# Cross attention on a folded query-key weight product, with a last stage that keeps all rows in SBUF

## The diff under test

The product of a query weight and a key weight is formed once, at the start (`fold_weights`), as are its bias terms. Cross attention then makes two feature matrices per group in place of four, and the scores multiply them by the raw context and by x1 transposed, of which a float32 copy is kept (`x1T_raw`). The value product has two columns more, which hold the per-token bias term of the scores; VectorE uses that term in the shift of the softmax. The value product is made for one source at a time, and the context of the next group is loaded once the scores have read the old one. The weights are loaded and split as before, but for the four query and key weights, which stay unsplit in the staging area. The last stage loads all rows in twelve pieces without buffers to reuse, and ScalarE normalises in place. The semaphores of the first stage are cleared in the second.

```diff
                 if exists(i):
-
-                    need(sp, cT_ready, i)
-                    sp.dma_start(cT_raw[:], d["cT"][:, :, bass.ts(i, GT)]).then_inc(cT_loaded, 16)
 
...
+                    need(sp, cT_ready, i)
+                    need(sp, xscores_done, G * i)
+                    sp.dma_start(cT_raw[:], d["cT"][:, :, bass.ts(i, GT)]).then_inc(cT_loaded, 16)
+                if exists(i - 2):
...
+                split_context(i - 1)
                 for j in range(G):
                     gate_ends(i - 2, j)
...
-                split_context(i)
...
+            def fold_weights():
+
+                pe.wait_ge(wx_loaded, 16)
+                pe.wait_ge(later_loaded, 16 * len(LATER_LOADS))
+                last = None
+                for s, (q, k) in enumerate(((0, 1), (2, 3))):
+                    for m in range(DC):
+                        for c in range(DC):
+                            last = pe.matmul(bank[6 + s][:, m * D:(m + 1) * D], wx_raw[:, q, c, m * P:(m + 1) * P], wx_raw[:, k, c, :],
+                                             start=(c == 0), stop=(c == DC - 1))
+                last.then_inc(folded, 1)
...
             def features(g, k):
 
                 if not exists(g):
                     return
-                kind = (KS, QS, QC, KC)[k]
-                src = cT if k < 2 else x1T
...
-                elif k == 2:
-                    need(pe, x1T_ready, g + 1)
-                    need(pe, feat_act, 2 * g + 1)
-                else:
-                    need(pe, feat_dve, 2 * g + 1)
                 last = None
                 for m in range(DC):
-                    last = split_product(bank[6 + k % 2][:, m * GT:(m + 1) * GT], lambda a, c: wx[:, a, kind, c, m * P:(m + 1) * P],
+                    last = split_product(bank[7 - k][:, m * GT:(m + 1) * GT], lambda a, c: wx[:, a, k, c, m * P:(m + 1) * P],
                                          lambda b, c: src[:, b, c, :], DC)
                 last.then_inc(feat_done, 1)
...
-            def cross_values(g, j):
+            def cross_values(g, j, s):
                 if not exists(g):
                     return
                 tok = slice(j * T, (j + 1) * T)
-                need(pe, (feat_act, feat_dve)[j], 2 * g + 2)
-                split_product(bank[6 + j][:, 0:D], lambda a, c: cT[:, a, c, tok], lambda b, c: wxv[:, b, 0, c, :], DC)
-                split_product(bank[6 + j][:, D:2 * D], lambda a, c: x1T[:, a, c, tok], lambda b, c: wxv[:, b, 1, c, :], DC).then_inc(xv_done, 1)
+                src = x1T if s == 0 else cT
+                if s == 1:
+                    need(pe, (feat_act, feat_dve)[j], g + 1)
+                else:
+                    need(pe, x1T_ready, g + 1)
+                    need(pe, xv_ready, 2 * G * g + j + 1)
+                split_product(bank[6 + j][:, 0:VW], lambda a, c: src[:, a, c, tok], lambda b, c: wxv[:, b, s, c, :], DC).then_inc(xv_done, 1)
...
             def cross_scores(g, j):
                 if not exists(g):
                     return
                 tok = slice(j * T, (j + 1) * T)
                 if j == 0:
-                    need(pe, feat_dve, 2 * g + 2)
-                need(pe, xv_ready, G * g + j + 1)
-                last = None
-                for s, (q, k) in enumerate(((QC, KS), (QS, KC))):
+                    need(pe, feat_act, g + 1)
+                    need(pe, feat_dve, g + 1)
+                need(pe, xv_ready, 2 * G * g + G + j + 1)
+                need(pe, x1T_copied, g + 1)
+                last = None
+                for s, keys in enumerate((cT_raw, x1T_raw)):
                     for c in range(DC):
-                        last = pe.matmul(bank[6 + j][:, s * T:(s + 1) * T], feat[:, q, c, tok], feat[:, k, c, tok],
+                        last = pe.matmul(bank[6 + j][:, s * T:(s + 1) * T], feat[:, s, c, tok], keys[:, c, tok],
                                          start=(c == 0), stop=(c == DC - 1))
                 last.then_inc(xscores_done, 1)
 
...
                     if s == 3:
-                        features(i - 1, 0)
+                        features(i - 1, 1)
                     if s == 4:
                         transpose_out(i, 0)
-                        features(i - 1, 1)
                         transpose_qk(i + 1, 0)
                     if s == 5:
                         project_v(i + 1, 0)
-                        features(i - 1, 3)
+                        cross_values(i - 1, 0, 1)
                     if s == 6:
-                        cross_values(i - 1, 1)
+                        cross_values(i - 1, 0, 0)
+                        cross_values(i - 1, 1, 0)
                         project_qk(i + 1, 1)
                     if s == 7:
                         project_out(i, 0)
@@ -799,11 +845,11 @@
                     if s == 3:
                         transpose_x1(i - 1)
                     if s == 4:
-                        features(i - 1, 2)
+                        features(i - 1, 0)
                     if s == 5:
                         transpose_xn(i - 2, 0)
                         transpose_xn(i - 2, 1)
-                        cross_values(i - 1, 0)
+                        cross_values(i - 1, 1, 1)
...
             def x1T_out(g):
                 if not exists(g):
                     return
-                need(act, xv_done, G * g)
+                need(act, xv_done, 2 * G * g)
+                need(act, xscores_done, G * g)
                 need(act, x1T_done, g + 1)
-                act.activation(x1T[:, 0].rearrange("p c (j t) -> p j c t", j=G), bank[5][:].rearrange("p (j c t) -> p j c t", j=G, c=DC),
-                               ACT.Copy).then_inc(x1T_high, 1)
-
...
-                    return
-                kind = (KS, QS, QC, KC)[k]
...
+            def fold_out():
+
+                act.wait_ge(folded, 1)
+                for s in range(2):
+                    act.activation(wx[:, 0, s].rearrange("p c n -> p (c n)"), bank[6 + s][:], ACT.Copy, scale=XSCALE).then_inc(folded_high, 1)
+                act.wait_ge(fold_columns, 1)
+                act.activation(wxv[:, 0, :, :, D:D + 1].rearrange("p s c o -> p s (c o)"), bank[6][:, 4:8].rearrange("p (s c) -> p s c", s=2),
+                               ACT.Copy, scale=XSCALE).then_inc(columns_high, 1)
...
                     return
                 need(dve, x1T_high, g + 1)
-                for j in range(G):
-                    last = dve.tensor_tensor(x1T[:, 1, :, j * T:(j + 1) * T], bank[5][:, j * D:(j + 1) * D].rearrange("p (c t) -> p c t", c=DC),
-                                             x1T[:, 0, :, j * T:(j + 1) * T].bitcast(F32), ALU.subtract)
-                last.then_inc(x1T_ready, 1)
...
+
+            def fold_low():
+
+                for s in range(2):
+                    dve.wait_ge(folded_high, s + 1)
+                    last = dve.scalar_tensor_tensor(wx[:, 1, s].rearrange("p c n -> p (c n)"), bank[6 + s][:], XSCALE,
+                                                    wx[:, 0, s].rearrange("p c n -> p (c n)").bitcast(F32), ALU.mult, ALU.subtract)
+                last.then_inc(folded_ready, 1)
+                dve.wait_ge(columns_high, 1)
+                dve.tensor_scalar(folded_bias[:].rearrange("p s c -> p (s c)"), bank[6][:, 0:4], XSCALE, None, ALU.mult)
+                dve.tensor_scalar(bxv[:, :, D:D + 1].rearrange("p s o -> p (s o)"), bank[6][:, 8:10], XSCALE, None, ALU.mult).then_inc(columns_ready, 1)
+                dve.scalar_tensor_tensor(wxv[:, 1, :, :, D:D + 1].rearrange("p s c o -> p s (c o)"), bank[6][:, 4:8].rearrange("p (s c) -> p s c", s=2), XSCALE,
+                                         wxv[:, 0, :, :, D:D + 1].rearrange("p s c o -> p s (c o)").bitcast(F32), ALU.mult, ALU.subtract).then_inc(columns_ready, 1)
...
-            def values_out(g, j):
+            def values_out(g, j, s):
                 if not exists(g):
                     return
                 n = G * g + j
                 need(dve, xav_done, n - 1)
-                need(dve, xv_done, n + 1)
-                dve.tensor_tensor(values[:, j], bank[6 + j][:], bxv[:], ALU.add).then_inc(xv_ready, 1)
+                need(dve, xv_done, 2 * G * g + (j + 1 if s == 1 else G + j + 1))
...
-                dve.tensor_scalar(xbias[:, j], xnmax[:, j], float(D) ** -0.5, None, ALU.mult).then_inc(xmax_ready, 1)
+                for s in range(2):
+                    c = values[:, j, s, D:D + 1]
+                    last = dve.tensor_scalar(xbias[:, j, s:s + 1], xnmax[:, j, s:s + 1], c, c, ALU.subtract, ALU.add)
+                last.then_inc(xmax_ready, 1)
...
+        SIZES = (2, 2, 4, 8, 8, 8, 8, 8, 8, 4, 2, 2)
...
+            def normalise(n):
+                at, size = STEPS[n]
+                need(act, shift_ready, n + 1)
+                for b in range(at, at + size):
+                    act.activation(total[:, b], total[:, b], ACT.Identity, scale=rstd[:, b], bias=shift[:, b]).then_inc(res_ready, 1)
+
+            def store(n):
```

(170 more changed lines are left out.)

84 lines of the change are left out of this document (40 added, 44 removed).

## What the kernel has to compute

```python
Q_char = _linear(char_emb, Wq_c, bq_c)
K_sub = _linear(subword_emb, Wk_s, bk_s)
V_sub = _linear(subword_emb, Wv_s, bv_s)
scores = jnp.einsum('bqh,bkh->bqk', Q_char, K_sub) * scale
char2sub = jnp.einsum('bqk,bkh->bqh', jax.nn.softmax(scores, axis=-1), V_sub)
Q_sub = _linear(subword_emb, Wq_s, bq_s)
K_char = _linear(char_emb, Wk_c, bk_c)
V_char = _linear(char_emb, Wv_c, bv_c)
scores2 = jnp.einsum('bqh,bkh->bqk', Q_sub, K_char) * scale
sub2char = jnp.einsum('bqk,bkh->bqh', jax.nn.softmax(scores2, axis=-1), V_char)
...
x = _layernorm(x + ffn(x))
```

## The kernel as it stood

| | us |
|---|---|
| median of three runs | 2097.44 |
| lowest and highest | 2095.12 to 2101.37 |
| the profiled execution, time | 2095.72 |
| the profiled execution, span | 2093.9 |
| TensorE busy | 1767.1 (84%) |
| VectorE busy | 1548.2 (74%) |
| GpSimd busy | 1155.8 (55%) |
| ScalarE busy | 855.1 (41%) |

### Its profile

One profiled execution on the slowest core, in us unless ns is written; L12 is line 12 of the kernel. 1 busy time (PEld: TensorE's weight loads), 2 busy tenths in 40 slices (PEclk: granted clock), 3 DMA queues, 4 the chain that ended last, 5 costly groups with the idle time before them and its releaser, 6 DMA issues. The chain is left out here.

```text
span 2093.9 us, 44149 instructions
## 1 busy us (share of the span) xinstructions
PE 1767.1 (84%) x13426; PEld 1508.1 (72%) x13426; DVE 1548.2 (74%) x3691; ACT 855.1 (41%) x2404; POOL 1155.8 (55%) x1642
## 2 busy tenths in 40 slices
PE   4999999999999999999999999961134999999960
PEld 3788888888888888888888888850133978888850
DVE  4678777777777777777787778758873877777749
ACT  3444454444444454445444544430042433343410
POOL 5545454545555555555554555330086788888834
PEclk9999999999999999999999999985567999999985
DMA  3111111111111111111111111100003544444428
GB/s 112 43 41 50 40 48 41 50 39 44 44 51 38 43 45 51 39 43 45 42 48 44 44 40 45 36 27 20 0 0 116 125 125 125 126 125 127 128 32 309
DMA packets 133613, 135.92 MB, mean 65 GB/s; under 512 B 32320, under 2 KB 117952, under 8 KB 129344
## 3 DMA queue, kind: packets, MB, share of 16 engines
q1 hardware_dynamic: 116928, 109.64, 17.4%
q0 software_dynamic: 14336, 17.35, 4.9%
q10 hardware_dynamic: 2304, 8.39, 1.0%
HBM read 83.83 MB, written 34.67 MB: 57 GB/s over the span
## 5 line engine op out<-in xcount | busy, mean ns | idle before, releaser
L834 ACT ACTIVATE probs_a<-bank,nmax 128x128 f32<-128x128 f32 x1024 | 291.9, 369 | 437.0 <-DVE nmax L1036 437.0
L571 PE MATMUL bank<-kblock,qkT 128*128 128x512 f32 x768 | 268.6, 458 | 0.0
L1036 DVE TENSOR_REDUCE nmax<-bank 128x4 f32<-128x512 f32 x256 | 175.6, 686 | 93.8 <-PE bank L571 93.7
L1773 PE MATMUL cbank<-xeT,w 128*128 128x512 f32 x768 | 196.6, 415 | 30.7 <-ACT h_full L1827 25.3
L426 POOL TENSOR_TENSOR by_cos<-qkb,rope_cos 128x512 f32<-128x512 f32 x64 | 82.0, 1281 | 234.9 <-DVE qkb L1012 234.9
L1773 PEld LDWEIGHTS cbank<-xeT,w 128*128 128x128 f32 x768 | 150.4, 199 | 72.1 <-ACT h_full L1827 31.4
L1827 ACT ACTIVATE h_full<-cbank,b 128x512 f32<-128x512 f32 x128 | 88.1, 688 | 235.8 <-PE cbank L1773 179.1
L1790 PE MATMUL cbank<-w,h 128*128 128x256 f32 x1536 | 183.4, 280 | 0.6 <-DVE h L1871 0.6
L1790 PEld LDWEIGHTS cbank<-w,h 128*128 128x128 f32 x1536 | 180.3, 188 | 1.8 <-DVE h L1871 1.0
L1045 DVE COPY probs_T<-bank 128x512 f32<-128x512 f32 x256 | 173.8, 679 | 0.4 <-PE bank L590 0.4
L571 PEld LDWEIGHTS bank<-kblock,qkT 128*128 128x128 f32 x768 | 147.0, 191 | 22.5
(11 more groups left out here) (243 smaller groups left out, 4606.6 us busy)
## 6 DMA issues: line engine op xcount, KB each, us to landing
w_raw<-in_w SPq DMA_DIRECT2D x32, 1024.0 KB
kblock<-qkT SPq DMA_DIRECT2D x1024, 16.0 KB, 1.8
normed_rows<-row SPq DMA_DIRECT2D x64, 136.0 KB, 1.7
xT_raw<-in_xT SPq DMA_DIRECT2D x64, 128.0 KB, 2.9
cT_raw<-in_cT SPq DMA_DIRECT2D x32, 256.0 KB, 3.1
xb<-in_x SPq DMA_DIRECT2D x32, 256.0 KB, 3.0
x_rows<-x SPq DMA_DIRECT2D x64, 128.0 KB, 1.7
total_d<-x_rows SPq DMA_DIRECT2D x16, 512.0 KB, 5.1
```

Of the source, the lines that this page charges most:

```text
L571: last = pe.matmul(bank[t % 2][:], qkT[:, j, a, c, :], kblock[:, b, c, h0:h0 + HU, :].rearrange("p h k -> p (h k)"), start=False, stop=(k ...
L834: last = act.activation(probs_a[:, t, h], bank[t % 2][:, h * T:(h + 1) * T], ACT.Exp, bias=nmax[:, UNITS * j + t, h:h + 1])
L1036: dve.tensor_reduce(out=nmax[:, UNITS * j + t], in_=bank[t % 2][:].rearrange("p (h k) -> p h k", h=HU), axis=AX_X, op=ALU.max, negate=True ...
L1773: last = pe.matmul(bank[m % 2][:], w1[:, k, a, c, m * P:(m + 1) * P], xeT[:, b, c, :], start=(s == 0 and c == 0), stop=(s == 2 and c == DC ...
```

## Measured

New time over old: 1.0058, so slower.

| | before | after |
|---|---|---|
| median, us | 2097.74 (4 runs) | 2109.55 (4 runs) |
| lowest and highest | 2095.12 to 2101.37 | 2107.96 to 2113.41 |
| span of the profiled execution | 2093.9 | 2105.9 |

The change made the kernel slower: the ratio is 1.0058, with a 95% interval of 1.0037 to 1.0078.

The account below looks back on a forecast made before the run. The prediction took TensorE as the bound of the attention stage (busy 787 of 800 us). Its terms, -106 for matmuls, +17 waits, +8 start, -6 last stage, sum to -87 us: 2010 us, range 1985 to 2042.

Parts of the forecast that it names:

- the 106 us: Attention stage: 24 of 48 feature matmuls a group go, 3.3 us a group, 106 us less over 32 groups.
- the folding at the start: Start: TensorE waits about 10 us for 16 matmuls, twenty tiny ones and two evacuations, less 2 us of splitting: +8 us.
- the term for waits: Attention stage: 17 us off the gain, for VectorE near its limit in some steps and the later low half.
- The last stage: Last stage: normalisation moves from VectorE to ScalarE, then transfers bind at 52 us; about 6 us fall.
- The way to a slower time: Attention stage: later context load or x1 chain holds TensorE over 3.3 us a group; 2121 us at 4; slower 0.04.

## Afterwards

### Why the prediction was wrong

The kernel was to fall by 87 us to 2010, and rose by 12 us to 2109.55: the attention stage gave none of the 106 us expected of it, and the folding at the start cost 14.3 us.

**The main cause.** The attention stage gave nothing back, because the removed matmuls had stood where TensorE would otherwise have waited, above all for VectorE. TensorE was busy 98% of the stage, and the prediction took that as the bound: 24 matmuls a group less, 3.3 us a group, 106 us in all. But 12 of them ran in unit 4, ahead of the product that needs VectorE's copy of the probabilities, and 12 in unit 5, ahead of the same product there. VectorE works without a pause from unit 3 into unit 4 (norm, gate, statistics, low half of x1 transposed, maxima, copy), and in the kernel before its copy already came 0.63 us late. With the matmuls gone, TensorE waits 0.57 us for ScalarE and 1.54 us for VectorE there, and the step takes 5.57 us for 5.63. In unit 5 it waits 0.51 us for VectorE's copy and 0.35 us for a bank that VectorE empties, and the little that is won there (0.42 us) is lost again in units 0 and 1 (0.27 and 0.14 us). A group takes 42.15 us for 42.20. Runs show it: with the 12 matmuls of unit 4 put back, unused, the kernel took 2107.12 us, no longer than without them. With VectorE's four gate operations left out and its row scaling moved to ScalarE in both kernels, and in the changed one the low half of x1 transposed moved behind the copy of the probabilities, the changed kernel took 2019.90 us and the one before 2077.25 us. The kernel before was not given that last move, so the 57 us between them belong to the change and the move together; that the matmuls of unit 5 filled a wait is read from the traces alone.

**The step that failed** is the term for waits, which was to cost 17 of the 106 us. The prediction named the place, "the steps where the gate statistics and the low half of x1 transposed stand together", and the later low half behind two ScalarE copies, but the waits took all of the 106 us. It compared VectorE's busy time with the group's (32 of 39 us), which is an average, when the unit had to be summed: from the maxima of unit 3 to the copy of unit 4 VectorE has 7.2 us of work in a row, which does not shrink.

**The two limits there lie close together.** In the changed kernel, taking four gate operations out of VectorE's unit 3 gave 45 us (2064.61 us; the same cut gave the kernel before 24 us), and then VectorE stood 0.78 us for ScalarE's second copy of x1 transposed. Moving the low half behind the copy of the probabilities, and the row scaling to ScalarE, gave 45 us more. That is 39.53 us a group, 2.1 of the 3.3 us below the kernel before with its own cuts (41.67 us); 0.56 us of the rest is the wait for ScalarE's copy of the heads' output, and where the other 0.6 us went is open.

**The folding at the start** was put at +8 us (about 10 us of work, less 2 us of splitting saved) and cost 14.3 us at the first group. The steps were the right ones, their sizes not: the 16 matmuls took 6.44 us where 4 us were expected, and the bias columns, which the prediction counted as twenty tiny matmuls, are 40 records in the trace that took 8.3 us. With 2.7 us of waits for the two evacuations that is 17.4 us, and TensorE begins 2.8 us earlier than it went on before. The granted clock was 0.58 and 0.57 in these two stretches, where the price of 0.25 us a matmul had been read at 1.00. With the folding left out the kernel took 2097.21 us, a ratio of 0.9996 to the kernel before (0.9986 to 1.0006). So without the folding there is no loss of 12 us; the 5.2 us won in the last stage went against 1.7 us between the stages, 1.1 us over the groups, and part of the start.

**The last stage** fell by 5.2 us, for about 6 us expected, though not by the mechanism given: transfers were to bind it. The chain that ended last holds loads only up to 2064.8 us, then VectorE's statistics up to 2085 us and ScalarE's normalisation to the end (64 operations, 32.7 us busy). That the size came near was luck.

**The way to a slower time** that the prediction named, a context load or x1 chain that holds TensorE over 3.3 us a group, did not come about: the trace shows no wait for the context, and the waits in unit 4 add to 2.1 us. With them the group stayed level; the start made the kernel slower.

### What to carry to other kernels

An engine that is busy 98% is the bound only in the steps in which nothing else ends later: before taking work out of it, sum the other engines' work in a row between two handovers of that very step, for the removed work may be filling their time. A wait of 0.6 us in front of one matmul, in a stage without other waits, was the sign here. Work done once at the start of a kernel is to be priced at the clock that the start shows, with nothing to hide it.

### What the runs showed of the hardware

TensorE's granted clock dropped at times in the attention stage of the changed kernel (0.99 on average from 400 to 1200 us), which it did not before (1.00). Unit 4 of an earlier group, in which TensorE had just waited 0.58 us for ScalarE as well:

```profile
599.72 0.43 PE L623 MATMUL bank<-probs_T,v_aug 128*32 128x128 f32 x8 [1.54 <-DVE probs_T L1103]
600.07 2.92 PE L540 MATMUL bank<-x1T,wx 128*128 128x256 f32 x12
```

After the same waits the 12 feature matmuls took 2.92 us for 1.70; the granted clock was 1.00 from 598 to 600 us, before they began, and 0.52 from 600 to 603 us, close to the lower level, 1.2 GHz. Such a group took 42.5 to 42.8 us for 42.15, about one group in three, some 4 us in all; why the others, with the same waits, kept their clock is open. With the 12 matmuls back in the wait the granted clock from 400 to 1200 us was 1.00, and the groups took 42.13 to 42.24 us.

Two small VectorE operations on 16 columns (the router's probabilities) grew from 383 and 225 to 749 ns on average. In the changed kernel they meet GpSimd's split of the context, here GpSimd and then VectorE:

```profile
662.70 1.29 POOL L435 TENSOR_TENSOR cT<-cT_raw,cT 128x512 fp32r<-128x512 f32 x1
663.95 0.72 POOL L467 TENSOR_TENSOR diff<-mixed 128x256 f32<-128x256 f32 x1
```

```profile
661.79 0.24 DVE L1276 TENSOR_SCALAR row<-lexp,lrec 128x16 f32<-128x16 f32 x1
...
662.76 1.26 DVE L1276 TENSOR_SCALAR row<-lexp,lrec 128x16 f32<-128x16 f32 x1
663.93 0.77 DVE L1277 TENSOR_SCALAR probs<-lexp,lrec 128x16 f32 x1
```

Each of the last two VectorE operations ends as the GpSimd operation beside it ends (664.0 and 664.7 us). The Trainium skill says in "SBUF — State Buffer", section "SBUF: two separate sides", that VectorE, in some of its operations, and GpSimd share a pair of ports that one of them holds for a whole instruction; the trace agrees, with 1.26 us for an operation that took 0.24 us at 661.79, where GpSimd ran only operations on one column. The step of TensorE through unit 0 is 0.27 us longer with it (6.07 for 5.80 us). It is a matter of when the two meet, not of the change's own work: in the kernel before without the four gate operations the two grew as well (749 and 774 ns), and that step took 6.06 us.
